# Rows of tokens scattered in DRAM to their expert slots, with two batches in each part, and the first maxima placed between the last projections

### What does this kernel compute?

```python
x = x + tanh(g_xattn[0]) * xattn(layernorm(x), ctx_512)   # causal self attention + cross attention, @ Wp + bp
x = x + tanh(g_ffn[0]) * ffn(layernorm(x))

def ffn(x):
    tokens = x.reshape(-1, hidden)
    topk_vals, topk_idx = top_k(tokens @ router_w.T, 2)
    weights = softmax(topk_vals)
    h = gelu(einsum('td,edf->etf', tokens, w1))       # erf form
    out_all = einsum('etf,efd->etd', h, w2)           # [8 experts, tokens, 256]
    return sum_k weights[:, k] * out_all[topk_idx[:, k], token]
```

### Which lines change?

- Each part now holds two batches (8 row tiles of 128 tokens, 23 slots; 46 slots in all, as before).
- The low and high halves of the normalised rows stay in SBUF. GpSimd scatters them to their slot rows in DRAM, 16 indirect stores for each part: those of the first part stand in the last batch's attention, those of the second part between the first slots. The slots are then loaded with plain transfers, issued by SyncE; the DRAM rows that no token fills are written ahead, in batch 1, with a copy of other rows.
- The results of the first part are stored in slot order by plain transfers and gathered by 16 indirect loads in the second part, between its scatters. The second part still scatters its results in token order and is loaded back at the end.
- The last batch's max tiles are spread over three steps; the first part's routing moves from the last batch's third and fourth step to its first and second. The last batch's own steps between the slots are drawn together.
- Eleven of the 27 tiles of the first maxima stand between the last batch's projections, and a group of constants is computed in batch 1's projections.

The diff, cut to its core:

```diff
-    N_OF = ((B - 1) * TT, TT)
+    N_OF = (B // 2 * TT, B // 2 * TT)
     SLOTS_OF = tuple((2 * n * P + NE * (P - 1)) // P for n in N_OF)
     SLOTS = sum(SLOTS_OF)
-    x2_dram = [nc.dram_tensor(f"x2_dram{p}", [n * P, 2 * C], F16).ap() for p, n in enumerate(N_OF)]
-    ys_dram = [nc.dram_tensor(f"ys_dram{p}", [2 * n * P + m * P, C], F32).ap()
-               for p, (n, m) in enumerate(zip(N_OF, SLOTS_OF))]
+    FIRST_LATE = SLOTS_OF[0]
+    xs_dram = [nc.dram_tensor(f"xs_dram{p}", [m * P, 2 * C], F16).ap() for p, m in enumerate(SLOTS_OF)]
+    ys_dram = [nc.dram_tensor("ys_dram0", [SLOTS_OF[0] * P, C], F32).ap(),
+               nc.dram_tensor("ys_dram1", [2 * N_OF[1] * P + SLOTS_OF[1] * P, C], F32).ap()]
...
-        FINAL = SHARED[:2] + [[2, 2, 1, 0, 0, 0, 0, 0], 8 * [0]]
+        FINAL = [[2, 2, 1, 1, 2, 2, 2, 2], [3, 3, 3, 2, 2, 2, 2, 2], [4, 4, 4, 3, 2, 2, 0, 0], 8 * [0]]
...
-                    tiles += {(2, 7): [("rank", 0, 0)], (3, 6): [("inverse", 0, 0)]}.get((g, u), [])
+                    tiles += {(0, 6): [("rank", 0, 0)]}.get((g, u), [])
...
+        first_tiles = max_tiles(0) + [("turn_max", 0, 0)]
+        EARLY = [0] + (NPJ - 1) * [1]
+        EARLY.append(AHEAD - sum(EARLY))
...
+        AT_Y, AT_PROJECT, AT_X, AT_LOGITS, AT_RANK, AT_INVERSE = 1, 3, 7, 9, 12, 18
...
+            rows = [carve(v_flat, b * V_WORDS, [P, TT, 2, C], F16) for b in range(B)]
...
+            FILLS = [(p, t) for p in range(2) for t in range(0, SLOTS_OF[p], TT)]
...
-                        if g == 1 and not first:
-                            sp.wait_ge(s_rowlo, b + 1)
-                            for half, rows in enumerate((rows_hi, rows_lo)):
-                                sp.dma_start(x2_dram[0][b * T - T:b * T, half * C:(half + 1) * C].rearrange(
-                                    "(t p) n -> p t n", p=P), rows).then_inc(s_rowout, 16)
+                        if b == 1 and g >= 1:
+                            sp.wait_ge(s_rowlo, 2)
+                            for p, t in FILLS[(g - 1) * 4:g * 4]:
+                                n_t = min(TT, SLOTS_OF[p] - t)
+                                sp.dma_start(xs_dram[p][t * P:(t + n_t) * P].rearrange("(t p) n -> p t n", p=P),
+                                             rows[0][:, 0:n_t].rearrange("p t l c -> p t (l c)")).then_inc(s_fill, 16)
...
+                def load_slot(s):
+                    p, k = part_of(s)
+                    if k == 0:
+                        sp.wait_ge(s_dispatch[p], 16 * 2 * N_OF[p])
+                    wait(sp, s_st, s - RB + 1)
+                    sp.dma_start(xs[:, s % RB], xs_dram[p][k * P:(k + 1) * P]).then_inc(s_xs[s % RB], 16)
+                def store_slot(s):
+                    sp.wait_ge(s_yev, s + 1)
+                    sp.dma_start(ys_dram[0][s * P:(s + 1) * P], y_sb[:, s % RB]).then_inc(s_yout[s % RB], 16)
+                def load_x1(b):
+                    sp.dma_start(x1_in[:, b % 2], x1_rows[b]).then_inc(s_x1in[b], 16)
+                def result(b):
+                    sp.wait_ge(s_acc, TT * (b + 1))
+                    sp.dma_start(out_rows[b].rearrange("t p c -> p t c"), x1_in[:, b % 2]).then_inc(s_out, 16)
+                for s in range(RB):
+                    load_slot(s)
+                sp.wait_ge(s_pv, B * 32)
+                sp.wait_ge(s_x1out, 16 * (B - 1))
+                load_x1(0)
+                load_x1(1)
+                for s in range(SLOTS):
+                    if s < FIRST_LATE:
+                        store_slot(s)
+                    if s + RB < SLOTS:
+                        load_slot(s + RB)
+                result(0)
+                result(1)
+                sp.wait_ge(s_out, 16 * 2)
+                load_x1(2)
+                def load_late(u, choice):
+                    at = choice * N_OF[1] * P + u * 2 * P
+                    return back[:, u // 2, choice, u % 2 * 2:u % 2 * 2 + 2], \
+                        ys_dram[1][at:at + 2 * P].rearrange("(t p) c -> p t c", p=P)
+                for s in range(SLOTS - RB, SLOTS):
+                    sp.wait_ge(*stored(s))
+                for u in range(4):
                     for choice in range(2):
-                        at = choice * N_OF[0] * P + b * T
-                        sp.dma_start(back[:, b % 2, choice], ys_dram[0][at:at + T].rearrange("(t p) c -> p t c", p=P)
-                                     ).then_inc(s_back[b], 16)
-                    sp.dma_start(x1_in[:, b % 2], x1_rows[b]).then_inc(s_back[b], 16)
-                def result(b):
-                    sp.wait_ge(s_acc, 4 * (b + 1))
-                    sp.dma_start(out_rows[b].rearrange("t p c -> p t c"), x1_in[:, b % 2]).then_inc(s_out, 16)
-                for n in range(RB):
-                    sp.wait_ge(s_yout[n], 16 * ((SLOTS_OF[0] + RB - 1 - n) // RB))
-                sp.wait_ge(s_x1out, 16 * (B - 1))
-                outputs_back(0)
-                outputs_back(1)
-                result(0)
-                sp.wait_ge(s_out, 16)
-                outputs_back(2)
-                result(1)
-                result(2)
-                for n in range(RB):
-                    sp.wait_ge(s_yout[n], 16 * ((SLOTS + RB - 1 - n) // RB))
-                for h in range(2):
-                    for choice in range(2):
-                        at = choice * N_OF[1] * P + h * 2 * P
-                        sp.dma_start(back_late[:, choice, 2 * h:2 * h + 2],
-                                     ys_dram[1][at:at + 2 * P].rearrange("(t p) c -> p t c", p=P)).then_inc(s_late[h], 16)
-                for h in range(2):
-                    sp.wait_ge(s_accl, h + 1)
-                    sp.dma_start(out_rows[B - 1, 2 * h:2 * h + 2].rearrange("t p c -> p t c"),
-                                 xa[:, 2 * h:2 * h + 2]).then_inc(s_out, 16)
-                sp.wait_ge(s_out, 16 * (B + 1))
+                        to, rows_ = load_late(u, choice)
+                        sp.dma_start(to, rows_).then_inc(s_late[u], 16)
+                for u in range(4):
+                    sp.wait_ge(s_accl, u + 1)
+                    t = slice(u % 2 * 2, u % 2 * 2 + 2)
+                    sp.dma_start(out_rows[2 + u // 2, t].rearrange("t p c -> p t c"),
+                                 x1_in[:, 0, t] if u < 2 else xa[:, t]).then_inc(s_out, 16)
+                sp.wait_ge(s_out, 16 * (2 + 4))
...
+                            if last and g >= 2:
+                                scatter_rows(0, 4 + 6 * (g - 2) + u)
...
-                        if last and g == G - 1:
-                            slots_of_tokens(0)
+                        if last and g == 1:
+                            for k in range(4):
+                                scatter_rows(0, k)
+                        if last and g >= 2:
+                            for k in range(2):
+                                scatter_rows(0, 4 + 6 * (g - 2) + 4 + k)
...
-                def slots_of_tokens(p):
-                    for choice in range(2):
-                        pool.wait_ge(s_slotat[p], choice + 1)
-                        pool.tensor_tensor(slot_hot[p][:, choice], slot_at[p][:, choice],
-                                           token[p][:].unsqueeze(2).broadcast_to([P, N_OF[p], SLOTS_OF[p]]),
-                                           ALU.mult).then_inc(s_slot[p], 1)
+                def scatter_rows(p, k):
+                    choice, i = divmod(k, N_OF[p])
+                    if k == 0:
+                        pool.wait_ge(s_dest[p], 1)
+                        pool.wait_ge(s_fill, 16 * len(FILLS))
+                        pool.wait_ge(s_rowlo, 1 + B // 2 * (p + 1))
+                    b, t = divmod(p * N_OF[0] + i, TT)
+                    pool.indirect_dma_start(xs_dram[p][:, :], bass.IndirectOffsetOnAxis(ap=dest[p][:, choice, i:i + 1], axis=0),
+                                            rows[b][:, t].rearrange("p l c -> p (l c)"), None).then_inc(s_dispatch[p], 16)
...
-                def gather(s):
-                    p, at = part_of(s)
-                    if at == 0:
-                        pool.wait_ge(s_rowout, 32 * (B - 1 + p) + 1)
-                        pool.wait_ge(s_inverse[p], 1)
-                    wait(pool, s_st, s - RB + 1)
-                    pool.indirect_dma_start(xs[:, s % RB, :], None, x2_dram[p][:, :],
-                                            bass.IndirectOffsetOnAxis(ap=source[p][:, at:at + 1], axis=0)
-                                            ).then_inc(s_xs[s % RB], 16)
                 def scatter(s):
                     p, at = part_of(s)
                     if at == 0:
-                        pool.wait_ge(s_inverse[p], 2)
+                        pool.wait_ge(s_target, 1)
                     pool.wait_ge(s_yev, s + 1)
-                    pool.indirect_dma_start(ys_dram[p][:, :], bass.IndirectOffsetOnAxis(ap=target[p][:, at:at + 1], axis=0),
-                                            y_sb[:, s % RB, :], None).then_inc(s_yout[s % RB], 16)
```

(122 more changed lines are left out.)

332 lines of the change are left out of this document (135 added, 197 removed).

### Where does the old version spend its time?

How to read it: one execution, slowest core, us unless ns; L and a number is a source line. 1 busy time by engine, 2 the same in 40 slices (tenths; PEclk the granted TensorE clock), 3 DMA queues, 4 the chain that set the end, 5 groups by cost and what they waited for, 6 DMA issues and landing times.

```text
span 668.4 us, 14169 instructions
## 1 busy us (share of the span) xinstructions
PE 588.3 (88%) x5538; PEld 313.9 (47%) x5538; DVE 512.7 (77%) x1093; ACT 384.3 (57%) x568; POOL 259.9 (39%) x298
## 2 busy tenths in 40 slices
PE   3899789999999999999999998998799879896881
PEld 2555423333334343334333333332298768786771
DVE  4666686899998888997988988977457676764873
ACT  4555303755665666675576665758765556553551
POOL 5100001133122243321424232344656888885851
PEclk9999956999999999999999999999999999997997
DMA  6889800121112322212421220301012232227544
GB/s 150 284 278 378 272 1 1 35 93 64 53 57 81 121 94 72 95 36 81 139 69 68 87 95 33 96 33 32 20 52 77 73 100 81 79 74 240 169 129 149
DMA packets 54594, 69.21 MB, mean 104 GB/s; under 512 B 7937, under 2 KB 45441, under 8 KB 54529
## 3 DMA queue, kind: packets, MB, share of 16 engines
q1 hardware_dynamic: 50112, 56.26, 25.7%
q0 software_dynamic: 4416, 12.06, 6.2%
HBM read 43.92 MB, written 24.38 MB: 102 GB/s over the span
## 4 chain that ended last, share of the span: by engine, by line
PE 52%; DVE 18%; POOL 12%; DMA 8%; issue 5%; ACT 3%; SPq 2%; DVEq 0%; POOLq 0%; ACTq 0%
PE bank L1604 12%; DVE negmax L1050 7%; POOL ys_dram L780 6%; PE bank L1488 5%; PE bank L1493 5%; PE bank L1647 5%; POOL v_all L771 4%; PE bank L1650 4%; PE bank L1501 3%; PE bank L1450 3%; DMA v_all<-x_dram,source 3%; DMA v_all<-x_dram,v_all 3%; PE bank L1457 2%; PE bank L1683 2%; PE bank L1559 2%
## 5 line engine op out<-in xcount | busy, mean ns | idle before, releaser
L864 ACT ACTIVATE probs_mem<-bank 128x1024 f32<-128x1024 f32 (+3 forms) x256 | 211.7, 865 | 158.8 <-PE bank L1650 157.9
L1050 DVE TENSOR_REDUCE negmax<-bank 128x1 f32<-128x512 f32 x256 | 159.8, 681 | 7.0 <-PE bank L1493 6.5
L1604 PE MATMUL bank<-probs_mem,v_all 128*32 128x512 f32 (+3 forms) x1024 | 116.8, 528 | 3.5 <-POOL probs_mem L729 2.1
L1647 PE MATMUL bank<-qk 64*128 64x512 f16 (+3 forms) x512 | 116.9, 344 | 1.6 <-ACT probs_mem L864 1.3
L1650 PE MATMUL bank<-maxrow,pick 64*128 64x512 f16 (+3 forms) x512 | 115.2, 340 | 0.0
L1493 PE MATMUL bank<-qk 64*128 64x512 f16 x256 | 92.0, 397 | 9.1 <-DVE negmax L1050 6.3
L728 POOL TENSOR_TENSOR pool_tick<-half_neg 128x1 f32<-128x1 f32 x64 | 13.1, 205 | 183.2 <-ACT probs_mem L864 182.5
L1683 PE MATMUL bank<-v_all,qk 128*128 128x128 f16 x1104 | 71.6, 223 | 0.3 <-issue 0.2
L1693 PE MATMUL bank<-qk,v_all 128*128 128x256 f16 x552 | 68.4, 274 | 1.2 <-DVE v_all L1299 1.2
L1683 PEld LDWEIGHTS bank<-v_all,qk 128*128 128x128 f16 x1104 | 66.0, 100 | 0.9 <-issue 0.6
L1299 DVE TENSOR_TENSOR v_all<-v_all 128x512 f16<-128x512 f32 x46 | 34.0, 738 | 40.5 <-ACT v_all L899 40.4
(11 more groups left out here) (211 smaller groups left out, 879.1 us busy)
## 6 DMA issues: line engine op xcount, KB each, us to landing
k_dram<-arena SPq DMA_DIRECT2D x32, 256.0 KB, 3.3
qk<-q_dram SPq DMA_DIRECT2D x16, 512.0 KB, 4.1
qk<-k_dram SPq DMA_DIRECT2D x16, 512.0 KB, 4.8
w_early<-in_L_ffn_w_dram SPq DMA_DIRECT2D x16, 512.0 KB, 3.7
q_dram<-arena SPq DMA_DIRECT2D x16, 256.0 KB, 3.3
probs_mem<-ys_dram SPq DMA_DIRECT2D x6, 512.0 KB, 6.8
arena<-in_x_dram SPq DMA_DIRECT2D x4, 512.0 KB, 4.4
xa<-in_x_dram SPq DMA_DIRECT2D x4, 512.0 KB, 3.9
```

What stands on the lines that cost most here:

```text
L864: act.activation(probs[:, u % 4, 2 * pair:2 * pair + 2, 0:n], bank[:, 2 * pair:2 * pair + 2, 0:n], ACT.Exp).then_inc(s_exp, 1)
L1050: ins = dve.tensor_reduce(negmax[:, par, q, c:c + 1], bk_, X, ALU.max, negate=True)
L1604: last = pe.matmul(bank[32 * j:32 * j + 32, SUM_BANK, q0:T], v_all[:, b if g >= 0 else b - 1, half, kt, h:h + 32], probs[:, kt, j, 0:T - q ...
L1647: pe.matmul(bank[:, j, 0:T - q0], k_st[rows_of(j), g, half, piece, kt * P:(kt + 1) * P], q_st[rows_of(j), g, half, piece, q0:T], start=Tru ...
```

### How long did it take before?

| what | value |
|---|---|
| median of 3 runs | 671.84 us |
| the profiled execution's own time | 670.17 us |
| its span in the trace | 668.4 us |
| mean granted TensorE clock | 0.962 |
| TensorE (PE) busy | 588.3 us (88%) |
| VectorE (DVE) busy | 512.7 us (77%) |
| ScalarE (ACT) busy | 384.3 us (57%) |
| GpSimd (POOL) busy | 259.9 us (39%) |

### What happened to the run time?

New time over old: 0.9878, so faster.

The changed kernel takes 662.49 us (median of 4 runs, 661.62 to 664.24), beside 671.70 us of the kernel before (4 runs, 668.75 to 674.73). The ratio is 0.9878, with a 95% interval of 0.9837 to 0.9919: it is faster, by about 1.2%. The medians differ by 9.2 us, half of the 18 us that were forecast; the ratio, which goes by all runs, stands for 8.2 us. The profiled execution took 661.62 us, its span is 659.9 us.

What follows compares the result with a forecast made beforehand. The prediction took the expert slots, 175 of 668 us, as the main source, with GpSimd's gathers and scatters keeping TensorE waiting. Terms -13 -7 -4 +4 = -20 us, taken as 18, gave 654 us, range 643 to 666 us.

Steps and rivals of the forecast that it cites:

- -13 us in the expert slots: Expert slots: with plain loads for gathers they run at TensorE's pace; 20 us plus about 4 us idle, 13 us expected.
- -7 us in front of the attention: First maxima: 11 tiles move into gaps between projections, winning half their time and most of 3 us of constants: 7 us.
- -4 us in the last batch's attention: Last batch: spreading its maxima and dropping the first part's one-hot work gives 4 us.
- +4 us in the final sum: Final sum: 8 to 16 additions of 0.45 us, with loads and stores doubled too, lose 4 us.
- Mechanism of the slots: Expert slots: one gather and one scatter take GpSimd 2.7 us of a slot's about 3.7 us, keeping TensorE waiting.
- strongest way to end slower: Second part's dispatches late, slot 23 waits 15 us, masks on GpSimd delayed, tail grows 8 us: 677 us; slower 0.06.
- The slow stretch from 600 to 617 us: Expert slots: TensorE works only 11.41 us there because the second part's gathers start late; about 4 us to win.

### Why was the prediction right in direction and wrong in size?

The forecast was 654 us, 18 us less; measured were 9.2 us less. Four terms made it up: -13 us in the expert slots, -7 us in front of the attention, -4 us in the last batch's attention, +4 us in the final sum. The traces show -9.4, -6.5, +3.1 and +4.3.

**The main cause of the gain** is that the rows of the slots in the second half no longer wait, neither for GpSimd, which gathered them slot by slot, nor behind one burst of 3 MB: from slot 23 to slot 45 the time falls from 81.5 to 64.0 us. For the gathers: with them alone replaced by plain loads (of rows that were not the slot's own, so its results are not the kernel's), the kernel before fell by 15.7 us, from 669.59 to 653.89 us, 4.9 us of it in slots 23 to 45. For the burst: the first part's results came back as 3 MB at once, behind which one gather took 8.30 us to land, and that slot took 10.64 us, 7.8 more than the 2.87 us of an undisturbed slot. With plain loads and the burst left in, one slot took 13.33 us, 10.5 too many; without this excess slots 23 to 45 would have taken 66.0 us there. So of the 17.4 us I estimate 5 to 8 us for the gathers and 8 to 10 us for the burst, by which of the two is taken away first, and some 2 us for the rest, such as the last batch's steps, which no longer reach into these slots.

**Mechanism of the slots: right, as far as the runs tell.** The forecast said that a gather and a scatter on GpSimd for each slot keep TensorE waiting. From 500 to 560 us GpSimd was busy 47.01 us, 3.7 of them in two other operations, and spent 8.9 us in issue between transfers, which the forecast left out of its 2.7 us for each slot. So its 78% busy share stood for an engine with about 4 us left, in which it waited for output copies. The run with plain loads also shortened the way to landing (2.0 us in the median, 3.6 for the gathers) and took the loads out from behind the scatters in GpSimd's order, so it doesn't show how much of the gain is GpSimd's time alone. The Trainium skill, page "DMA: Bandwidth & Descriptors", section "SWDGE vs HWDGE vs iDMA", says that the descriptors of a transfer issued from GpSimd are computed by software there, those of SyncE's by hardware. The traces agree as far as they show it: GpSimd is held 1.36 us on average by a gather, SyncE's queue 0.43 us in the median by a slot's plain load of the same 128 KB.

**Size of the slots: a step that failed, -9.4 us for -13.** The forecast saw 24 us to be won (20 of them from 7.5 us of idle time in 60, which is 22 us of 175), counted 13, and kept the rest back for the last batch's steps and for 16 dispatches, 22 us at 1.35 us each, that must fit between routing and slot 23. They ran from 536.7 to 563.3 us, 26.6 us, since 0.3 us of issue goes with each; with the last one's landing and the first load it was 30.1 us from the first dispatch to rows in hand (566.8). TensorE wants these rows two slots ahead, and had work until 558.8 us, 22 us from the first dispatch. It stood still for 8 us and then ran its first matmuls at the lower clock. With half of the dispatches left out (and half of that part's rows not put in place), the gap was gone and the time was 653.18 us: 8 us, by the ratios to the kernel before (0.9758 and 0.9878). The forecast named late dispatches as its strongest way to end slower, with a wait of 15 us, but gave no such wait a place in its sum: it held the dispatches' length against the room as a whole, and never set their start against the deadline.

**Expected of the first part and not there.** The first 20 slots take 70.4 us, where the kernel before took 68.9. GpSimd was relieved there too, but the last batch's own steps, which had been strung over almost 30 slots, were drawn into 20. Only 1.5 us of it was the order of loads and stores in SyncE's queue, as a run with that order turned round showed; in it the slots with those steps kept their 4.1 to 5.5 us. The kernel before with plain loads and its steps left apart needed 62.1 us. That the steps standing close together are the cause is read from these traces; no run set them apart again in the changed kernel.

**A row was misread.** The slow stretch from 600 to 617 us, with TensorE busy 11.41 us, was put down to the second part's gathers starting late. They had started at 587.9 us. What was late was one gather already issued, held up 8.30 us by the results being loaded. The row itself said so: its DMA share was 0.75 at 236 GB/s, against 0.27 at 81 GB/s from 500 to 560 us. With plain loads in place of the gathers the gap behind the same burst stayed (a load took 8.72 us to land, a slot 13.33 us), so it is the burst's and not the gathers'. Cutting the burst into two halves helped little: one gather still took 7.08 us to land, the two slots concerned took 12.2 instead of 13.5 us, and the kernel took 673.63 instead of 670.33 us. In the changed kernel, where the results come back in 16 single gathers, no slot load took longer than 3.9 us; what this spreading gives by itself was not run.

**Front of the attention: right, -6.5 us for -7.** The forecast took half the time of the eleven moved tiles (3.7 us) and most of the 3 us of constants. With all tiles put back behind the last projection, the first exponential came at 102.87 us, between 99.9 us with the tiles moved and 106.4 us without either change (means of four and three traces, which scatter by up to 0.8 us). That is some 2.9 us for the tiles (2.6 by a later mark) and 3.5 us for the constants, which were moved into batch 1's projections. The total was right with slightly too much given to the tiles. In the time of the kernel the tiles don't show (662.92 and 662.49 us).

**The last batch's attention: the step that failed most, +3.1 us for -4.** The forecast counted work taken away (the one-hot matrices of the first part, 5.2 us of VectorE) and did not ask where the routing went. It went from the third and fourth step, where VectorE was busy 22.6 of 38.2 us, to the first and second, where it was busy 44 of 50 us. With the maximum tiles left in their old places, these two steps grew by 4.8 us and the other two gave back 2.4. Spreading the tiles moved much of the loss to the third step and gained nothing that shows in the time (659.69 us with the tiles in their old places, 662.49 with them spread); between traces at the full clock it gained 0.7 us. Of the +3.1 us, 1.2 are a dip of the clock in the second step of the profiled execution: of four traces with the same tiles there, the two with 26.4 us have a granted clock of 0.94 in it and the two with 25.1 us have 1.00. What is left is +1.8 us for -4, so the step failed without the dip too. Whether the 16 dispatches on GpSimd add to the loss was not tried.

**The final sum: right, +4.3 us for +4.** It was priced as 8 more additions at 0.45 us and twice the bytes. In the traces the additions behind the last slot stretch over 8.2 us instead of 4.1, 3.5 us of it for the 8 more additions; what stands before and behind them is as long as it was.

### What carries over to other kernels?

When work is moved ahead of a consumer, write down its start, its length with the issue gaps, and the deadline; a sum of durations "that must fit" is not yet a check. Before a block of work is moved, read the busy time of the steps that receive it, not of the whole stage; and idle time there is no guarantee, since 6.7 us of VectorE's work put into two steps with 6.4 us of idle time still cost 4.8 us. And when one engine waits for a transfer, look at what else is on the DMA engines in that stretch before blaming the transfer's start.

### What did the runs show of the hardware?

The landing times of the slot rows, 128 KB each, as least, median and most, first of the gathers in the kernel before, then of the plain loads in the changed kernel:

```profile
DMA to landing us min/median/max: 2.7/3.6/8.3
DMA to landing us min/median/max: 1.9/2.3/3.9
```

Beside 3 MB asked for within 5 to 8 us, with the DMA engines' busy share at 0.96 and above, such a transfer took 8.3 us (indirect, GpSimd) and 8.7 us (plain, SyncE) to land, and 7.1 us (indirect) beside 1.5 MB. In this pair the kind of transfer made little difference to the wait. The Trainium skill, page "DMA: Bandwidth & Descriptors", section "Anatomy of one DMA — SWDGE (gpsimd) path", fits a GpSimd transfer with 2.0 us + bytes / 436e3, from which I estimate 2.3 us for 128 KB. The gathers of the kernel before took 2.7 us at the least and 3.6 us in the median, so for rows picked by index this case lies above the fit.

After 8 us without work TensorE ran its first 24 up matmuls in 2.56 us instead of 1.34 and the 12 down matmuls behind them in 1.57 instead of 1.31, and was back at its usual pace in the next slot. The granted clock was 0.50 from 564 to 570 us, which is the lower (1.2 GHz) of its two levels, and 1.00 from 571 us on; the gap cost 1.5 us more than its own length. With half of the dispatches left out there was no such gap, and the clock stayed at 1.00. In the kernel before, after 5.6 us without work, the same 24 matmuls took 2.56 us as well.
